# A multi-stage network on one core: one GpSimd product placed two slots earlier, and three loads issued by ScalarE instead of SyncE

### What is the reference?

```python
# state-space block, for each direction and batch element (T = 512 steps, 256 channels, 16 states)
dt = softplus(x_dbl[..., :8] @ dt_w.T + dt_b)
def step(h, inp):
    dt_i, B_i, C_i, u_i = inp
    dA = exp(dt_i[:, :, None] * A)
    h = dA * h + dt_i[:, :, None] * B_i[:, None, :] * u_i[:, :, None]
    return h, einsum('bds,bs->bd', h, C_i)
...
# attention, 16 heads of 8, causal, after a rotation of q and k by position
scores = einsum('bhqd,bhkd->bhqk', q, k) / sqrt(8)
out = einsum('bhqk,bhkd->bhqd', softmax(masked(scores)), v)
```

### Which lines change?

In the state-space stage, POOL's `pool_du` stands after slot 9 instead of after slot 11, and in the stage's start four of PE's steps for the second unit move: with the loop over five first spreads, the steps stand after spreads 0, 2, 3 and 4 instead of 0, 1, 2 and 3. In attention, the three DMAs of each `kst` load move from SyncE's stream to ScalarE's: for the first two batch elements after the copies of its parts, later after the exponentials of slot 8 (PAIRS). They wait there for the stored parts. SyncE keeps the load of `qst`.

```diff
@@ pool_turn @@
                 if j == 7 and more:
                     pool_dt(pool, u + 1, 1 - p)
-                if j == 11 and more:
+                if j == 9 and more:
                     pool_du(pool, u + 1, 1 - p)
@@ state-space stage, start of PE's stream @@
                 for s in range(5):
                     pe_spread(pe, s, s, 0, True)
-                    if s < 4:
-                        pe_step(pe, FIRST[9 + s], None, 0, 0)
+                    if s != 1:
+                        pe_step(pe, FIRST[9 + max(0, s - 1)], None, 0, 0)
@@ attention @@
+        def act_load_k(act, b, pb):
+            act.wait_ge(parts_stored, 64 * b + 64)
+            for a in range(3):
+                act.dma_start(kst[pb][24 * a:24 * a + 24, :],
+                              scratch_k[pb].rearrange("c (j h) t -> (c j) (h t)", h=HEADS)).then_inc(st_loaded[pb], 16)
+
         def act_turn(act, c):
             for slot in SLOTS_T:
                 if slot < PAIRS:
                     act_exps(act, c.t, slot)
                 elif c.more_m:
                     act_exps(act, c.t + 1, slot - PAIRS)
+                if slot == PAIRS and c.more_p:
+                    act_load_k(act, c.t + 2, c.p)
@@ load_stack, SyncE @@
             sp.dma_start(qst[pb][0:MROW, :], scratch_q[pb].rearrange("a c (j h) t -> (a c j) (h t)", h=HEADS)).then_inc(st_loaded[pb], 16)
-            for a in range(3):
-                sp.dma_start(kst[pb][24 * a:24 * a + 24, :],
-                             scratch_k[pb].rearrange("c (j h) t -> (c j) (h t)", h=HEADS)).then_inc(st_loaded[pb], 16)
@@ attention, start of ScalarE's stream @@
                 for b in range(2):
                     for step in range(4):
                         act_part(act, b, step)
+                    act_load_k(act, b, b)
```

### What did one profiled run look like?

How to read it: one execution, slowest core, us unless ns; L and a number is a source line. 1 busy time by engine, 2 the same in 40 slices (tenths; PEclk the granted TensorE clock), 3 DMA queues, 4 the chain that set the end, 5 groups by cost and what they waited for, 6 DMA issues and landing times. The chain is left out here.

```text
span 2077.7 us, 23347 instructions
## 1 busy us (share of the span) xinstructions
PE 1640.2 (79%) x7291; PEld 729.5 (35%) x7291; DVE 1349.6 (65%) x1529; ACT 1007.7 (48%) x1641; POOL 998.0 (48%) x524
## 2 busy tenths in 40 slices
PE   7777787777787787775855946698888889879998
PEld 5222222222222222221354734354444445543333
DVE  3089989989998999999552113466566566384444
ACT  3576666666666766674122513054444455541111
POOL 1179989989998998998442152211110110050000
PEclk8989989988988988987867976589999999978999
DMA  3134334443443333343003220502333330100001
GB/s 139 37 88 103 92 83 100 102 102 93 102 102 97 95 86 80 93 103 81 16 28 103 82 68 9 153 28 53 79 79 79 79 79 4 46 0 0 0 0 40
DMA packets 78636, 145.41 MB, mean 70 GB/s; under 512 B 10214, under 2 KB 40782, under 8 KB 76854
## 3 DMA queue, kind: packets, MB, share of 16 engines
q1 hardware_dynamic: 75350, 134.98, 25.3%
q0 software_dynamic: 3216, 9.51, 1.4%
HBM read 87.27 MB, written 23.53 MB: 53 GB/s over the span
## 5 line engine op out<-in xcount | busy, mean ns | idle before, releaser
L614 POOL TENSOR_TENSOR PR<-H,CS 128x1024 f32<-128x1024 f32 x256 | 599.8, 2361 | 94.1 <-DVE H L590 76.1
L590 DVE TENSOR_TENSOR_SCAN H<-DA,X 128x1024 f32<-128x1024 f32 x192 | 431.2, 2273 | 0.0
L484 PE MATMUL psY<-PR,fold 128*64 128x512 f32 x1024 | 310.3, 702 | 6.8 <-POOL PR L614 6.8
L578 DVE TENSOR_TENSOR X<-DU,psB 128x1024 f32<-128x1024 f32 x192 | 235.7, 1228 | 114.7 <-DMA DU<-ab 96.5
L1322 ACT ACTIVATE a_PT<-a_psS 128x512 f32<-128x512 f32 x320 | 181.3, 601 | 157.1 <-PE a_psS L1226 153.4
L1369 DVE TENSOR_REDUCE a_MX<-a_psM 128x1 f32<-128x384 f32 (+3 forms) x352 | 206.5, 636 | 72.9 <-PE a_psM L1241 71.7
L566 ACT ACTIVATE DA<-DT,negA 128x511 f32<-128x511 f32 x384 | 249.5, 710 | 1.1
L1240 PE MATMUL a_psM<-a_kst,a_qst 72*128 72x512 bf16 (+3 forms) x512 | 148.7, 338 | 24.6 <-DMA a_kst<-scratch_k 14.0
L1225 PE MATMUL a_psS<-a_qst,a_kst 75*128 75x512 bf16 (+3 forms) x512 | 141.6, 325 | 17.0 <-DMA a_qst<-m_scratch 15.7
L625 POOL TENSOR_TENSOR XS<-DU,BS 128x1024 f32<-128x1024 f32 x64 | 151.1, 2360 | 0.0
L464 PE MATMUL psB<-ST,sel 96*128 96x512 bf16 x128 | 56.2, 439 | 119.0 <-DVE X L578 118.4
(11 more groups left out here) (268 smaller groups left out, 2739.7 us busy)
## 6 DMA issues: line engine op xcount, KB each, us to landing
CS<-c_rows SPq DMA_DIRECT2D x128, 256.0 KB, 3.9
DT<-W SPq DMA_DIRECT2D x64, 256.0 KB, 4.2
DU<-ab SPq DMA_DIRECT2D x64, 256.0 KB, 4.1
BS<-c_rows SPq DMA_DIRECT2D x64, 256.0 KB, 5.1
scratch_q<-a_partsq SPq DMA_DIRECT2D x24, 384.0 KB, 3.3
a_qst<-scratch_q SPq DMA_DIRECT2D x8, 1152.0 KB
a_kst<-scratch_k SPq DMA_DIRECT2D x24, 384.0 KB
scratch_k<-a_partsk SPq DMA_DIRECT2D x8, 384.0 KB, 4.6
```

The lines of the kernel that those rows point to most:

```text
L484: last = nc.tensor.matmul(psY[h * HP:(h + 1) * HP, n % 2 * T:(n % 2 + 1) * T], fold[:, :], chunk(PR[n % 4], h), start=False, stop=n >= NS - 2)
L578: nc.vector.tensor_tensor(both(X[s % 2][:, :]), DU[p][:, at:at + 2, :], psB[:, :].unsqueeze(1).to_broadcast([P, 2, T]), ALU.mult).then_inc ...
L590: nc.vector.tensor_tensor_scan(H[s % 4][:, :], decay, x, 0.0, ALU.mult, ALU.add).then_inc(scan_done, 1)
L614: nc.gpsimd.tensor_tensor(both(PR[s % 4][:, :]), both(H[s % 4][:, :]), CS[q % 2][:, s // 2 % 2, :].unsqueeze(1).to_broadcast([P, 2, T]), A ...
```

### How long did it take before?

| what | value |
|---|---|
| median of 3 runs | 2088.88 us (2082.01 to 2089.71) |
| profiled execution, its own time | 2079.41 us |
| its span | 2077.7 us |
| busy PE | 1640.2 us (79%) |
| busy DVE | 1349.6 us (65%) |
| busy ACT | 1007.7 us (48%) |
| busy POOL | 998.0 us (48%) |
| mean granted TensorE clock | 0.865 of full speed |

### What was expected?

VectorE was taken to pace the state-space stage, with GpSimd limiting next; 15 units at 3.3 us gave 49 us and attention was to move little: 2088 - 49 = 2039, about 2040 us, range 2022 to 2068.

### What happened to the run time?

The edit saved 2.5% of the run time.

| what | before | after |
|---|---|---|
| median of 4 runs | 2089.3 us (2082.01 to 2089.86) | 2036.6 us (2027.4 to 2041.03) |
| ratio, with its 95% interval | | 0.975 [0.971, 0.979] |
| profiled execution, its own time | 2079.41 us | 2041.03 us |
| its span | 2077.7 us | 2039.3 us |
| state-space stage, start of the first product with B to start of the last YZ | 899.1 us (106.2 to 1005.3) | 845.5 us (108.8 to 954.3) |

The kernel is 52.7 us faster by the medians. The stage that holds the first half of the change is 53.6 us shorter in the trace, and attention, which holds the second, is the same within a microsecond.

What follows compares the result with a forecast made beforehand.

Steps and rivals of the forecast that it cites:

- GpSimd's dt x u was late: State-space stage: with two PR products of about 2.34 us behind dt x u, DU lands about 4.7 us sooner.
- The PR products put behind it do no harm: State-space stage: the two PR products end 2.4 us later, but four PR buffers leave VectorE room for that.
- GpSimd is close to its limit: State-space stage: 51.9 us of GpSimd products against 52.3 us a unit; gain counted as 3.3 us a unit, 49 us.
- the 15.7 us wait for the maxima's round trip: Attention: TensorE's 15.7 us of waiting comes before the stack's loads are issued, so it stays.
- The 14.0 us wait for the first k stack: Attention: this single wait may lose 1 to 3 us as q and k go out from two streams.
- ScalarE's issuing may cost as much in later turns: Attention: ScalarE's issuing of loads may cost as much later as the 1 to 3 us saved on the first k stack.
- at worst GpSimd gives back the 49 us: State-space stage, slower case: GpSimd delivers XS and PR late in every unit; with delayed exponentials 2100 us; slower 0.04.
- k loads held in ScalarE's stream delay its exponentials: Attention, slower case: exponentials 2 us late in six turns; with the 49 us given back 2100 us; slower 0.04.

### Why was the prediction right, and where it was incomplete?

The main cause of the measured 52.7 us is that the next unit's DU (dt x u, spread over partitions by four DMAs) now lands before VectorE asks for it. VectorE paces the state-space stage of 16 units with 16 slots each; in 15 of the units it stood still for 4.0 us at the product of slot 15, 60.1 us in all, and after the change that wait is zero. With this part of the change alone the kernel took 2038.99 us against 2089.96 us, and the stage was 50.0 us shorter.

Point by point:

- *GpSimd's dt x u was late because two PR products (H times C, one a slot) stood ahead of it, though its inputs were there; moving it brings DU about 4.7 us sooner.* Right. With one PR product moved out of the way instead of two, 1.6 us of each 4.0 us stop were left (24.2 us in 15 units): the stop shrinks by a PR product of 2.36 us for each slot.
- *The PR products put behind it do no harm, as there are four buffers.* Right. No scan waits for PR in the trace after.
- *GpSimd is close to its limit (51.9 us of products in a unit that keeps 52.3 us without the stop); XS, its own product with B, may end some tenths late for slot 15, so that 3.3 us of each 4.0 us remain, 49 us (15 x 3.3 is 49.5).* Right in size, 50.0 us with this part alone, but by luck in what it set aside: XS was late 11 times by up to 0.4 us in that run, 3.4 us in all, and the larger part of what came back was not GpSimd's. VectorE's waits for TensorE's spread of B rose by 9.2 us, and those at YZ, the product that ends a unit, fell by 3.4 us. The limit itself was read from a long unit: 56.3 us, where the mean was 55.1 us, which leaves 51.1 us without the stop. GpSimd keeps up all the same, as back to back its products start 2.31 us apart (622.20 and 624.51 after the change) and not 2.36: 350 of them kept it busy for 811.1 us there, 2.32 us each, which is 51.0 us for 22.
- *In attention the 15.7 us wait for the maxima's round trip stays.* Right: 15.5 us.
- *The 14.0 us wait for the first k stack may lose 1 to 3 us as q and k go out from two streams.* Not seen: it was 14.3 us after, and 13.4 us with the k loads alone, where the kernel's time was 0.9995 of before [0.9978, 1.0011]. From the issue of q to the first maxima it took 16.4 us before (1309.91 to 1326.30) and 16.7 us after (1264.81 to 1281.56). All of the four loads were already issued within 1.6 us from one stream; in the 14.8 us that were left the DMA engines were busy for 0.81 of the time (1311.5 to 1326.3), so there was little for a second stream to save. The Trainium skill says under "DMA: Bandwidth & Descriptors", section "Issuing engines are not separate DMA queues", that starting DMAs from several engines saves only the time of the sequencer. The trace agrees: that time was 0.34 us for q and 1.20 us for k before, and no gain beyond it was seen.
- *ScalarE's issuing may cost as much in later turns, and at worst GpSimd gives back the 49 us and k loads held in ScalarE's stream delay its exponentials by 2 us in six turns.* Neither was seen: attention took 453.0 us against 453.7 us.
- *What the prediction left out:* the sum had no term for TensorE's reordered start, which the change also contains. It removed two waits of 3.88 and 2.46 us for the first spreads of B; alone, it shortened the stage by 4.6 us and the kernel to 0.9955 of before [0.9936, 0.9975], which is somewhat more than the stage accounts for; the rest is not explained. So 50.0 and 4.6 us make the stage's 53.6 us to about a microsecond, and the predicted 2040 us was a little high against 2036.6 us.

Where the returned time sits is shown by the timeline of the kernel after, in a unit where VectorE waits for the spread of slot 8:

```profile
603.70 1.98 PE L454 MATMUL pp<-UZ,W 128*128 128x512 f32 x4 [0.48 <-ACT W L541]
...
605.62 1.08 PE L484 MATMUL psY<-PR,fold 128*64 128x512 f32 x4
...
606.63 0.39 PE L464 MATMUL psB<-ST,sel 96*128 96x512 bf16 x1
...
607.14 1.23 DVE L578 TENSOR_TENSOR X<-DU,psB 128x1024 f32<-128x1024 f32 x1 [0.75 <-PE psB L464]
```

TensorE reaches the spread only after a step for the next unit's dt, which waited for ScalarE, and a fold of PR; VectorE, no longer stopped once a unit, is there first. These waits are of 0.2 to 1.4 us, 20 in all; 16 of them come 8 to 16 us after the start of YZ, two in the first unit, and two some 40 us after a YZ. That the order of TensorE's stream makes them is read from the trace; no run moved the spread, so it is not shown by experiment. GpSimd has little left as well: its waits for H in the stage fell from 76.1 to 22.0 us. A unit now takes 52.2 us (15 intervals of YZ from 171.6 to 954.3), against 55.1 us before (178.1 to 1005.3).

### What carries over to other kernels?

When the pacing engine stops once per unit on a DMA, follow the chain back to the engine that makes its source, and look whether that engine runs a backlog whose results nobody yet waits for: putting the source ahead gains one backlog item per place, until the stop is gone (here 4.0, 1.6 and 0 us with none, one and two products of 2.36 us passed). Count what the others have left before you price it, since part of the freed time comes back as waits for them (here 9 of 60 us). Read every hunk of a diff: a few lines in a prologue were worth 4.6 us, and the one with the most code nothing.

### What did the runs show of the hardware?

The four loads of one pair of stacks, 2304 KB, took 16.4 us from the first issue to the first use when one engine issued all four, and 15.9 us (1310.12 to 1326.0) and 16.7 us when two engines shared them: the number of issuing streams did not set the time. The DMA engines were busy for 0.78 to 0.79 of it in all three; the bytes were not varied. Four DMAs of 256 KB that spread dt x u took 3.2 us to issue and a median of 4.1 us each from issue to landing, and VectorE could go on 7.0 us after GpSimd had ended their source (603.71 to 610.72). The stretch behind attention, whose instructions are the same in all these kernels, took 297.2 us with a granted clock of 0.94 of full speed in the kernel before and 297.3 us at 0.94 with only TensorE's start changed, but 304.0 us at 0.92 with only the k loads moved, 304.0 us at 0.92 with only dt x u moved by two slots, and 304.2 us at 0.92 after the full change (the clocks are means over stretches at 2.4 and at 1.2 GHz). A single pair of traces can so be 7 us apart in a stretch that nobody touched.
